# Splitting a bias on other engines and moving work within four in-order engine queues, in a fused depool and feed-forward kernel

## What was changed

- The bias's low part is now made by GpSimd on 128 partitions into a new tile `bias_lo`, and ScalarE copies its lower 64 partitions into `bias_rows`; VectorE did the subtraction before. Batch 0's decay product doesn't wait for it: it adds the bias by one fp32 product of a row of ones.
- For half 0, `residual(0)` (x1) stands before the statistics of half 1, `dp_low(0)` before `recip1_half(0)`, and `root1_half(0)` after two other casts of ScalarE.
- `attend(1)` becomes `attend_second`, with its products in another order; `attend(3)` stands ahead of `decay(1)`; two idle products fall away.
- In VectorE's loop `make_pick(b + 1)` stands ahead of `residual(i)`, `low2(14)` behind `residual(15)`, and the part that rebuilds `own_rows` for batches 4 to 7 comes in step 5 instead of 4; TensorE's own wait for it before `spread(3)` falls away.
- TensorE waits for `w2_split` after `gather(2)` and not before `transpose2(1)`, and for `flag_set` in step 3.

```diff
@@ -67,6 +67,7 @@
         ones = sb("ones", [P, P])
         half_w = sb("half_w", [P, P], F32R)
         bias_rows = sb("bias_rows", [P, D], F32R)
+        bias_lo = sb("bias_lo", [P, D], F32R)
         idle_w = sb("idle_w", [P, 2 * D], BF16)
         first_sb = sb("first_sb", [P, F_END])
         w1_raw = first_sb[:, F_W:F_G].rearrange("p (k e) -> p k e", k=KB)
@@ -350,9 +351,13 @@
             A.mul(c_g[:], c_sb, tg[0:R, 1:2]).then_inc(s["c_gated"], 1)
             act.wait_ge(s["second_in"], 16)
             A.mul(w2_s[:], w2_raw, tg[:, 1:2]).then_inc(s["w2_scaled"], 1)
-            root1_half(0)
             dp_high(0)
             high1(2)
+            root1_half(0)
+
+            act.wait_ge(s["bias_low"], 1)
+            act.wait_ge(s["bias_hi"], 1)
+            A.copy(bias_rows[P // 2:, :], bias_lo[P // 2:, :]).then_inc(s["bias_split"], 1)
             A.mul(b2_b, b2_b, tg[:, 1:2]).then_inc(s["b2_scaled"], 1)
             high1(3)
             ctx_squares(1)
@@ -544,14 +549,10 @@
                             row_sums[:, :, LO - 1:LO].to_broadcast([P, 2, HI]), ALU.mult)
             V.tensor_copy(inrow[:], row_sums).then_inc(s["inrow_kept"], 1)
             own_part(0, inrow_ps[:, 0:LO])
-
-            dve.wait_ge(s["bias_hi"], 1)
-            V.tensor_tensor(bias_rows[P // 2:, :], b1_b[P // 2:, :], bias_rows[P // 2:, :].bitcast(F32), ALU.subtract
-                            ).then_inc(s["bias_split"], 1)
             sums1(0)
             make_pick(0)
+            dp_low(0)
             recip1_half(0)
-            dp_low(0)
             dve.wait_ge(s["s1_done"], 1)
             dve.wait_ge(s["a_done"], 1)
             for j in (0, 1):
@@ -562,8 +563,8 @@
             dve.sem_inc(s["t_done"], 1)
             dve.wait_ge(s["totals"], 1)
             V.tensor_scalar(beyond[:], total_ps, float(P), None, ALU.is_gt).then_inc(s["flag_in"], 1)
+            residual(0)
             sums1(1)
-            residual(0)
             recip1_half(1)
             dve.wait_ge(s["w2_scaled"], 1)
             dve.wait_ge(s["w2_corr"], 1)
@@ -582,12 +583,17 @@
             sums1(4)
             for i in range(1, H + 2):
                 b = i // 2
-                if 1 < i <= H:
+
+                if 1 < i <= H and i != H - 1:
                     low2(i - 1)
                 if i + 4 < H:
                     sums1(i + 4)
+                if i % 2 == 1 and b + 1 < B:
+                    make_pick(b + 1)
                 if i < H:
                     residual(i)
+                if i == H - 1:
+                    low2(i - 1)
                 if i <= H:
                     recip2(i - 1)
                 if i % 2 == 0 and b + 1 < B:
@@ -595,13 +601,12 @@
                 if i < H:
                     sums2(i)
                 if i % 2 == 1 and b + 1 < B:
-                    make_pick(b + 1)
                     dp_low(b + 1)
                 if i % 2 == 1 and b + 2 < B:
                     recip1(b + 2)
                 if i > 1:
                     finish(i - 2, by_tile=i == H + 1)
-                if i == 4:
+                if i == 5:
                     V.tensor_copy(inrow_ps[:, LO:], inrow[:, 1]).then_inc(s["inrow_up"], 1)
                     dve.wait_ge(s["inrow_up"], 1)
                     own_part(1, inrow_ps[:, LO:])
@@ -709,6 +714,8 @@
             pool.wait_ge(s["w1_hi_ready"], 1)
             G.tensor_tensor(w1_lo[:], w1_f[:], w1_hi[:].bitcast(F32), ALU.subtract).then_inc(s["w1_split"], 1)
             low1(1)
+            pool.wait_ge(s["bias_hi"], 1)
+            G.tensor_tensor(bias_lo[:], b1_b, bias_rows[:].bitcast(F32), ALU.subtract).then_inc(s["bias_low"], 1)
             low1(2)
             low1(3)
             add_x(1)
@@ -735,6 +742,20 @@
                 for _ in range(n):
                     T.matmul(b_ps[1][:].rearrange("p j d -> p (j d)"), idle_w[:, 0:P], idle_w[:], start=True, stop=True)
 
+            def attend_second():
+
+                wait(pe, "xt_hi_done", 2)
+                for x in (xt_hi, xt_lo):
+                    if x is xt_lo:
+                        wait(pe, "xt_lo_done", 2)
+                    for j in (0, 1):
+                        for k in range(KB):
+                            for w in (w1_hi, w1_lo) if x is xt_hi else (w1_hi,):
+                                last = T.matmul(a_ps[1][:, j, :], x[:, 1, j, k, :], w[:, k, :],
+                                                start=j + k == 0 and x is xt_hi and w is w1_hi,
+                                                stop=x is xt_lo and j == 1 and k == KB - 1, skip_group_check=True)
+                last.then_inc(s["a_done"], 1)
+
             def attend(i):
                 wait(pe, "xt_lo_done", i + 1)
 
@@ -807,12 +828,15 @@
 
                 wait(pe, "dpl_done", b)
                 T.matmul(dp_ps[:, 0:D], decay_t, u_sb[:], start=True, stop=False, skip_group_check=True)
-                if b > 0:
-                    add_row_bias()
-
-            def add_row_bias():
-                T.matmul(dp_ps[:, 0:D], half_w[:], bias_rows[:], start=False, stop=True, skip_group_check=True
-                         ).then_inc(s["dp_mm"], 1)
+                if b == 0:
+
+                    pe.wait_ge(s["gb_scaled"], 1)
+                    last = T.matmul(dp_ps[:, 0:D], ones[0:1, :], b1_b[0:1, :], start=False, stop=True,
+                                    skip_group_check=True)
+                else:
+                    last = T.matmul(dp_ps[:, 0:D], half_w[:], bias_rows[:], start=False, stop=True,
+                                    skip_group_check=True)
+                last.then_inc(s["dp_mm"], 1)
 
             def spread(b):
                 wait(pe, "expanded", b // 4 + 1)
@@ -848,13 +872,9 @@
             attend_first(False)
             pe.wait_ge(s["con_in"], 16)
             decay(0)
-            keep_warm(2)
             attend_first(True)
             spread(0)
-            pe.wait_ge(s["half_made"], 1)
-            pe.wait_ge(s["bias_split"], 1)
-            add_row_bias()
-            attend(1)
+            attend_second()
             pe.wait_ge(s["inrow_kept"], 1)
             T.matmul(total_ps, batch_same, inrow[:, :, LO - 1], start=True, stop=True).then_inc(s["totals"], 1)
             gather(0)
@@ -875,23 +895,26 @@
             last.then_inc(s["w2_mean"], 1)
             for i in range(1, H + 2):
                 b = i // 2
-                if i == 2:
-                    pe.wait_ge(s["w2_split"], 1)
-                    pe.wait_ge(s["flag_set"], 1)
                 if 1 < i <= H:
                     transpose2(i - 1)
+                if i == 1:
+                    attend(3)
+                    pe.wait_ge(s["half_made"], 1)
+                    pe.wait_ge(s["bias_split"], 1)
                 if i % 2 == 1 and b + 1 < B:
                     decay(b + 1)
-                    if i == 5:
-
-                        wait(pe, "expanded", 2)
                     spread(b + 1)
-                if i + 2 < H:
+                if 1 < i < H - 2:
                     attend(i + 2)
                 if i == H:
                     ffn(i - 2)
                 if i < H:
                     gather(i)
+                if i == 2:
+                    pe.wait_ge(s["w2_split"], 1)
+                if i == 3:
+
+                    pe.wait_ge(s["flag_set"], 1)
                 if i > 1 and i != H:
                     ffn(i - 2, by_tile=i == H + 1)
```

More of the change, by code:

```diff
@@ L186, in build_gated_depool_ffn @@
                  "w2_gated", "w2_mean", "w2_ready", "w2_hi_ready", "w2_split", "gb_scaled", "ginit_up", "b2_scaled",
-                 "bias_hi", "bias_split", "lens_read", "ends", "idx", "hots", "counted", "bounds", "own", "inrow", "inrow_up", "inrow_kept", "expanded",
+                 "bias_hi", "bias_low", "bias_split", "lens_read", "ends", "idx", "hots", "counted", "bounds", "own", "inrow", "inrow_up", "inrow_kept", "expanded",
                  "totals", "flag_in", "flag_set",
```

## The program it belongs to

```python
def reference(x, ctx_2048, mask_BxS2_if0, g_xattn, g_ffn, W_in, b_in, g_res, g_init, W, b, V_r, C):
    # x: 8 x 512 x 256, ctx: 8 x 1024 x 512, mask (patch lengths): 8 x 1024, all eps as in the kernel
    n = layernorm(x)
    h = rmsnorm(n) * g_res @ W_in.T + b_in
    u = (rmsnorm(ctx) * g_init)[..., :256]
    s = scan over patches: s[t] = exp(-dt) * s[t-1] + exp(-0.001) * u[t]
    plug = clip(cumsum(boundary_mask) - 1, 0, 1023)      # one patch for each of the 512 tokens
    x = x + tanh(g_xattn) * (s[plug] + h)
    n = layernorm(x)
    return x + tanh(g_ffn) * (n @ W.T + b + (n @ V_r) @ C.T)
```

## Where the time went without the edit

| | |
|---|---|
| time, median of 3 runs | 93.56 us (93.22 to 93.58) |
| profiled execution | 93.87 us |
| its span | 91.6 us |
| mean granted TensorE clock | 0.996 of full speed |
| busy: PE | 81.2 us (89%) |
| busy: DVE | 76.5 us (84%) |
| busy: POOL | 63.9 us (70%) |
| busy: ACT | 51.4 us (56%) |
| chain that ended last | DVE 40%, PE 34%, issue 10%, POOL 6%, DMA 3% |

### One profiled run, no edit

One profiled execution on the slowest core, in us unless ns is written; L12 is line 12 of the kernel. 1 busy time (PEld: TensorE's weight loads), 2 busy tenths in 40 slices (PEclk: granted clock), 3 DMA queues, 4 the chain that ended last, 5 costly groups with the idle time before them and its releaser, 6 DMA issues.

```text
span 91.6 us, 1864 instructions
## 1 busy us (share of the span) xinstructions
PE 81.2 (89%) x601; PEld 70.9 (77%) x602; DVE 76.5 (84%) x180; ACT 51.4 (56%) x132; POOL 63.9 (70%) x61
## 2 busy tenths in 40 slices
PE   4799999999599999589999999999999999699910
PEld 1284778668498998379979997999799989598800
DVE  1279999999899699967997999799979976999920
ACT  0599929866996648613956395649553343331100
POOL 6302946699999988894598959887999582854000
PEclk9999999999999999999999999999999999999998
DMA  1999999999995740390033012302030311033341
GB/s 22 320 388 358 406 403 405 406 410 398 398 411 213 299 179 0 59 381 25 0 114 114 4 48 73 114 0 113 5 117 4 114 58 56 0 122 114 117 177 60
DMA packets 6827, 16.05 MB, mean 175 GB/s; under 512 B 896, under 2 KB 1408, under 8 KB 6816
## 3 DMA queue, kind: packets, MB, share of 16 engines
q1 hardware_dynamic: 6384, 15.44, 44.7%
q10 hardware_dynamic: 432, 0.47, 1.9%
HBM read 11.71 MB, written 4.19 MB: 174 GB/s over the span
## 4 chain that ended last, share of the span: by engine, by line
DVE 40%; PE 34%; issue 10%; POOL 6%; DMA 3%; DVEq 1%; ACT 1%; ACTq 0%
PE a_ps L746 12%; DVE x_sb L433 8%; DVE out_sb L457 6%; PE b_ps L799 6%; DVE bn L411 5%; DVE pick L480 5%; PE t_ps L774 4%; PE g_ps L786 4%; DMA lens<-in_mask 3%; DVE x1t_lo L437 3%; PE dp_ps L809 3%; DVE dp_lo L472 2%; POOL t_sb L691 2%; PE plug_ps L821 2%; PE plug_ps L822 1%
## 5 line engine op out<-in xcount | busy, mean ns | idle before, releaser
L686 POOL TENSOR_TENSOR xt_lo<-in_sb,xt_hi 128x512 fp32r<-128x512 f32 x16 | 20.6, 1288 | 12.3 <-ACT xt_hi L305 6.8
L681 POOL TENSOR_TENSOR out_sb<-x_sb,second_sb 128x512 f32<-128x512 f32 x16 | 20.7, 1291 | 7.1 <-DVE x_sb L433 7.1
L328 ACT CAST x1t_hi<-t_ps 128x512 fp32r<-128x512 f32 x16 | 9.4, 588 | 19.3 <-PE t_ps L774 19.3
L691 POOL TENSOR_TENSOR t_sb<-t_sb,in_sb 128x512 f32<-128x512 f32 x15 | 19.4, 1293 | 0.7 <-ACT t_sb L314 0.7
L746 PE MATMUL a_ps<-w_hi,xt_hi 128*128 128x256 f32 x60 | 18.6, 311 | 0.0
L799 PE MATMUL b_ps<-w_hi,x1t_hi 128*128 128x256 f32 x62 | 17.4, 281 | 0.1
L799 PE MATMUL b_ps<-w_lo,x1t_hi 128*128 128x256 f32 x62 | 17.2, 277 | 0.0
L799 PE MATMUL b_ps<-w_hi,x1t_lo 128*128 128x256 f32 x62 | 17.2, 277 | 0.0
L746 PE MATMUL a_ps<-w_hi,xt_lo 128*128 128x256 f32 x60 | 16.8, 279 | 0.0
L746 PE MATMUL a_ps<-w_lo,xt_hi 128*128 128x256 f32 x60 | 16.7, 279 | 0.0
L433 DVE TENSOR_TENSOR x_sb<-g_ps,t_sb 128x512 f32<-128x512 f32 x16 | 11.0, 686 | 6.1 <-PE g_ps L786 6.1
(11 more groups left out here) (119 smaller groups left out, 164.2 us busy)
## 6 DMA issues: line engine op xcount, KB each, us to landing
in_sb<-in_x SPq DMA_DIRECT2D x16, 512.0 KB, 8.9
out_x<-out_sb SPq DMA_DIRECT2D x15, 256.0 KB, 2.1
ctx_sb<-in_ctx SPq DMA_DIRECT2D x8, 256.0 KB, 7.2
second_sb<-in_second SPq DMA_DIRECT2D x1, 384.0 KB, 6.3
first_sb<-in_first ACTq DMA_DIRECT2D x1, 258.0 KB, 3.4
gb_sb<-in_gain_bias SPq DMA_DIRECT2D x1, 256.0 KB, 5.3
out_x<-out_sb SPq DMA_DIRECT2D x2, 128.0 KB, 2.9
con<-in_consts ACTq DMA_DIRECT2D x1, 131.0 KB, 4.8
```

Source lines behind the costliest of these rows:

```text
L328: A.copy(x1t_hi[:, i % 2], t2_ps[:]).then_inc(s["hi2"], 1)
L681: G.tensor_tensor(out_sb[:, i], x1_sb[:, i % 3], b2_b.unsqueeze(1).to_broadcast([P, 2, D]), ALU.add).then_inc(s["x1b_done"], 1)
L686: G.tensor_tensor(xt_lo[:, i % XR], xt_sb[:, i], xt_hi[:, i % XR].bitcast(F32), ALU.subtract).then_inc(s["xt_lo_done"], 1)
L691: G.tensor_tensor(t_sb[:, i % TR], t_sb[:, i % TR], x_sb[:, i], ALU.add).then_inc(s["tx_done"], 1)
```

## Measured

Change in run time: -2.4%.

The changed kernel took 91.50 us (median of 10 runs, 90.33 to 92.35) beside 93.48 us (median of 10, 93.05 to 95.49) of the kernel before; the ratio is 0.9755 with an interval of 0.9708 to 0.9802. (The ratio leaves out runs over 1.5% above the fastest of the same kernel.) Twelve executions of the changed kernel have their clock listed, and they fall apart by it: nine at a mean granted clock of 0.980 to 0.981 with a median of 91.86 us, three at 0.994 to 1.000 with 90.33, 90.37 and 90.47 us. The profiled execution took 91.97 us, with a span of 89.8 us at a clock of 0.981. So its profile shows what the change did and also a stretch at a lower clock.

The account below looks back on a forecast made before the run. From about 24 us on, TensorE and VectorE were taken to bound the kernel in turn. Gains of 0.6 (start), 1.1 (own_rows), 0.3 (steady batches) and 0.7 us (end) sum to 2.7 us: 93.56 becomes about 90.9 us, range 90.1 to 92.2.

Parts of the forecast that it names:

- Start: At the kernel's start: the pick fills VectorE's idle time, so x1 of half 1, and TensorE with it, comes 0.6 us earlier.
- Middle: At TensorE's 1.38 us wait for own_rows: the wait goes, VectorE pays for the rebuild one step later; 1.1 us gained.
- Steady batches: Three batches of the steady part: TensorE idles only 0.14 us in each, so at most that each, 0.3 us together.
- End: At the kernel's end: a pick made before the residual removes TensorE's 0.75 us wait for the last pick; 0.7 us gained.
- Moving low2(14) behind residual(15): At the end, in VectorE's loop: only exchanges two pieces of VectorE's work and brings nothing by itself.
- The other side: Picks hold x1 back 0.2 us in seven batches, own_rows' rebuild costs 0.8 us: 94.2 us; chance of slower 0.05.

## Review

### Why the prediction was right in its sum and wrong in its steps

The prediction was 90.9 us, with a range of 90.1 to 92.2 us; measured were 91.50 us beside 93.48 us, a ratio of 0.9755. Direction and range hold, and the gain of 2.0 us is three quarters of the forecast 2.7 us. But that the sum came out so well is in part luck: the start was forecast 0.6 us faster and was slower, the middle and the steady batches brought more than forecast, and a fall of the clock that was in no term took about 1.6 us back in most runs. Times of stretches below are read from the profiled executions.

**The main cause.** The gain is the pick, a 0.73 us operation of VectorE, moved ahead of x1 in each odd step, into time in which VectorE waited for TensorE anyway: in a steady batch its wait for the gather fell from 0.63 to 0.23 us. That move alone, on the kernel before, took 90.93 us beside 93.08 us, ratio 0.9793 (0.9762 to 0.9824). With the rebuild of own_rows for batches 4 to 7 one step later on top of it, and TensorE's wait for it gone, the kernel took 90.42 us beside 93.57 us on another chip, ratio 0.9661 (0.9613 to 0.9710), the same within the noise as the 0.9644 (0.9587 to 0.9701) of the whole change there. In the traces the pick alone makes 2.66 us of the way from the first decay product to the last output, and own_rows on top of it 0.64 us. All the rest of the change, the bias, the reordered start, attend(3) and the last low2, brings nothing that can be told from zero in the times; in the traces it costs 0.34 us.

**Start, forecast: x1 of half 1, and TensorE with it, 0.6 us earlier. This step failed.** TensorE's transposes of half 1 began 13.61 us after the first decay product and not 13.36 us, so 0.25 us later. Three things went wrong with it. The forecast took half of VectorE's 0.93 us as gain, and its next pick waited 0.93 us for the spread product. Of these, 0.62 us are the fp32 product of the bias, which now stands ahead of that product on TensorE. Counted from the first decay product, x1 of half 0 came 0.51 us earlier (4.68 against 5.19 us), but the statistics of half 1 were pushed behind it, and the gated second weight came 0.56 us later (6.42 against 5.86 us). What hangs on it came later too, x1 of half 1 by 0.48 us. And attend(3) ahead of the decay takes only 0.28 us off the path to x1 of half 1 (13.89 us with it put back), because that path ends in VectorE's statistics, pick and addition: VectorE is busy 3.00 of 3.00 us from 22 to 25 us. The pick fills the 0.65 us in which VectorE was idle, but it does so ahead of x1 and takes 0.72 us, so x1 can't come earlier by it. TensorE's work was taken out of its waiting time, which left one gap of 1.87 us. That the loss is 0.25 and not 0.48 us is due to the wait for GpSimd's low part of the second weight, which the change moved behind the next gather: before, x1 was done at 24.03 us and the transposes began at 24.29 us, behind that low part; now they begin 0.05 us after x1.

**The clock, not in the sum at all.** In nine of twelve listed executions of the changed kernel the clock averaged 0.98 over the run. Only one of them has a trace, and it shows where: from 25 to 28 us, just behind that gap, the granted clock is 0.60, and from 27 to 29 us it is 0.50. TensorE goes on at the lower of its two levels, 1.2 GHz instead of 2.4, for part of that stretch, and the matmuls of attend(4) start 0.21 us apart instead of 0.115:

```profile
25.47 0.30 PE L767 MATMUL a_ps<-w_hi,xt_lo 128*128 128x256 f32 x1
25.58 0.40 PE L767 MATMUL a_ps<-w_hi,xt_hi 128*128 128x256 f32 x1
25.78 0.41 PE L767 MATMUL a_ps<-w_lo,xt_hi 128*128 128x256 f32 x1
25.99 0.41 PE L767 MATMUL a_ps<-w_hi,xt_lo 128*128 128x256 f32 x1
```

From the transposes of half 1 to those of half 2 the kernel needs 5.49 us, where a run at full clock needs 3.89 us. These 1.6 us are never won back (the next stretch takes 17.62 us in both), and they fit what separates the two kinds of run: a median of 91.86 us against 90.37 us. So what the change can do, where the clock mostly holds, is 3.0 us (90.60 beside 93.57 us when it was measured again); the fall of the clock took about half of it back in most runs of the first comparison. The Trainium skill says in "TensorE: Matmul & The Clock Gate", section "What's actually happening", that the clock knows a half and a full rate, set by how busy TensorE has been, and that at its start the same kernel can show a different count of slow matmuls from run to run. The two spacings, 0.21 and 0.115 us, agree; here it is a fall in the middle of the kernel that comes in some runs and not in others.

What releases the fall is not settled. With idle products in the gap, four of four runs kept a clock of 0.998 or more; with attend(3) put back between two gaps of 1.12 and 0.79 us, four of four kept 0.990 or more. But the unaltered kernel didn't run beside them. In a later comparison, on another chip, it kept its clock in three of four runs, and the profiled one of these had a gap of 1.86 us. And the kernel before with only the rebuild of own_rows moved fell in its profiled run to 0.58 from 10 to 14 us, where this gap can't play a part, just behind waits of TensorE of 1.16 and 0.50 us. The gap is a likely part of the cause, not shown to be all of it.

**Middle, forecast 1.1 us: 1.8 us.** The middle is the stretch from the transposes of half 2 to the decay product of batch 4. The mechanism was right, the size was not. I thought of TensorE's wait of 1.38 us for own_rows as the gain, trimmed by VectorE's lack of time. The traces divide it in another way: the pick alone shortened this stretch from 19.41 to 18.41 us, own_rows alone to 18.69 us, both together to 17.60 us. The two add up nearly, 1.00 + 0.72 us beside 1.81 us, so own_rows brings about as much without the early pick as with it. In both cases VectorE's rebuild makes TensorE wait one step later, 0.94 us in the kernel with own_rows alone and 0.28 us in the changed kernel.

**Steady batches, forecast at most 0.14 us each: 0.40, 0.38 and 0.07 us.** The three batches from the decay product of batch 4 to that of batch 7 took 25.11 instead of 25.96 us, 0.85 us less and not 0.3 us. (Three times 0.14 us is 0.42 us, of which the sum counted 0.3 us.) Two of them won nearly three times their bound. The third, where VectorE has less to do, had run in 8.43 us with TensorE never waiting and had almost nothing to give. The bound was read from the idle time of TensorE, 0.14 us in a batch, and that isn't one. A busy matmul row is 0.28 us long while the next one starts 0.115 us later, so the row's end covers the first part of any wait, and the first matmuls behind a wait are longer. In the chain it can be read: the transposes behind a wait take 0.66 us, those that follow other work 0.44 us, the decay products 0.49 against 0.43 us. The right price was in the trace before: the chain's back-to-back pieces of one batch, 2 x (1.39 + 0.47 + 1.38 + 0.44) + 0.43 + 0.12 + 0.23 + 0.21 = 8.35 us, beside batches of 8.78, 8.75 and 8.43 us. The changed kernel's batches took 8.37 us on average. The Trainium skill's "Perfetto Trace Analysis", section "Tensor Engine Instruction (MATMUL, LD_WEIGHTS)", says that the end of such a row is estimated from the size of the instruction and not observed; the overlap of 0.28 us rows at a spacing of 0.115 us fits with reading starts and not ends.

**End, forecast 0.7 us: 0.65 us.** This step held. From the last decay product to the start of the last output it took 13.24 instead of 13.89 us. It is the early pick that does it: the kernel with the picks alone needs 13.20 us. Moving low2(14) behind residual(15) was said to bring nothing, and it brings nothing: the kernel with the picks alone doesn't have it.

**The other side**, 94.2 us by picks that wait for their spread product and hold x1 back and by a rebuild of own_rows without room, didn't come. (Its two terms are 1.4 and 0.8 us, and the 94.2 us can't be added up from them.) In the steady part the second spread product starts at 56.48 us, takes 0.38 us, and the pick runs at 57.83 us. Only at the start did a pick wait for its spread product, the 0.93 us above. The lack of room was real: moved without the early picks, own_rows gave 0.72 us of the 1.38 us of its wait.

### What to carry to other kernels

Where two engines hand a loop back and forth, look at the one that idles for its partner, and put into that wait any operation of its own that depends on nothing the partner is about to deliver; a 0.7 us operation moved this way gave 2.1% here, more than all the rest of the change. It wins no more than the partner's wait in that stage: 0.4 us in two batches, nearly nothing in the third. Take the room to be won in a stage from the difference between its period and the sum of the bound engine's back-to-back pieces in the chain, not from its idle time: 8.78 less 8.35 us gives 0.43 us, and 0.40 us were won. And before work is pulled ahead on an engine whose next input another engine sets, ask what it leaves behind: here it won 0.28 us and left a gap of 1.87 us, after which TensorE's clock fell in one profiled run and held in another.

### What the runs showed of the hardware that wasn't expected

The granted clock can fall in the middle of a busy kernel behind a gap of 1.87 us, at a cost of 1.6 us in the trace, and the same program can also keep it. In one comparison 9 of 12 executions had a mean clock of 0.98, in another 1 of 4; the profiled ones had gaps of 1.87 us, with the fall, and of 1.86 us, without it. Another kernel fell at 10 us in its profiled run, and 2 of its 11 runs had this mean clock. Idle time of TensorE in the rows was a poor bound: 0.14 us of it in a batch hid 0.40 us that could be won.
